# Last stage of a four-block vision kernel: sums of the second channel block on ScalarE, pooling weights on ScalarE, score's first product by rstd

**Profile.** How to read it: one execution, slowest core, us unless ns; L and a number is a source line. 1 busy time by engine, 2 the same in 40 slices (tenths; PEclk the granted TensorE clock), 3 DMA queues, 4 the chain that set the end, 5 groups by cost and what they waited for, 6 DMA issues and landing times.

```text
span 210.4 us, 2709 instructions; the slowest of 8 cores (206.8 to 210.4 us)
## 1 busy us (share of the span) xinstructions
PE 189.5 (90%) x969; PEld 91.7 (44%) x969; DVE 138.1 (66%) x267; ACT 110.6 (53%) x214; POOL 35.3 (17%) x27
## 2 busy tenths in 40 slices
PE   7299959999899999999999989799998986997793
PEld 2169535565323235445434432132435675643341
DVE  2541495899674434679953969946667726579994
ACT  2111514468588934459998995664950702045700
POOL 4000654479900300000000000003700000000000
PEclk9759979999999999999999999999999999999699
DMA  6998963041000000000000000000000000000002
GB/s 140 267 293 167 283 227 98 3 109 44 5 1 0 3 0 0 0 0 0 3 0 3 0 0 0 0 2 0 5 0 0 0 0 3 0 0 3 0 0 100
DMA packets 4042, 9.25 MB, mean 44 GB/s; under 512 B 893, under 2 KB 2173, under 8 KB 3646
## 3 DMA queue, kind: packets, MB, share of 16 engines
q1 hardware_dynamic: 3774, 8.56, 15.1%
q0 software_dynamic: 256, 0.52, 1.0%
HBM read 6.96 MB, written 0.52 MB: 36 GB/s over the span
## 4 chain that ended last, share of the span: by engine, by line
PE 62%; DVE 18%; ACT 12%; DMA 3%; issue 3%; SPq 1%; POOL 1%; DVEq 0%; POOLq 0%
PE PSB L1252 13%; PE PSB L1686 5%; PE PSB L1278 4%; PE PSB L1326 4%; PE PSB L1387 4%; PE PSB L1376 3%; DMA X<-in_x 3%; ACT BIG L502 3%; PE PSB L1610 3%; PE PSB L1361 3%; PE PSB L1403 2%; PE PSB L1234 2%; PE PSB L1488 2%; PE PSB L1562 2%; PE PSB L1545 2%
## 5 line engine op out<-in xcount | busy, mean ns | idle before, releaser
L1234 PE MATMUL PSB<-WARM 128*128 128x512 f16 x84 | 23.1, 427 | 1.5 <-DVE EPS L721 1.5
L817 DVE TENSOR_REDUCE NEGMAX<-PSB 128x2 f32<-128x512 f32 x32 | 20.2, 679 | 2.1 <-PE PSB L1361 1.9
L425 ACT ACTIVATE BIG<-PSB 128x512 f32<-128x512 f32 x32 | 17.3, 598 | 4.0 <-PE PSB L1376 3.8
L712 POOL MEMSET BIG<- 128x5780 f32 x1 | 4.9, 4914 | 72.1 <-PE PSB L1545 72.1
L1234 PEld LDWEIGHTS PSB<-WARM 128*128 128x128 f16 x84 | 8.8, 112 | 12.5 <-issue 5.0
L1361 PE MATMUL PSB<-KST,QST 96*128 96x256 f16 x64 | 11.6, 273 | 1.2 <-DVE NEGMAX L817 0.6
L1686 PE MATMUL PSB<-BIG,WDS 128*128 128x512 f32 x22 | 11.4, 681 | 1.1 <-ACT WDS L641 1.1
L1376 PE MATMUL PSB<-QST,KST 98*128 98x512 f16 x32 | 11.4, 383 | 0.6 <-ACT BIG L425 0.4
L1278 PE MATMUL PSB<-XDS,WK 128*96 128x256 f32 x32 | 9.3, 436 | 2.4 <-DVE XDS L801 2.4
L1361 PEld LDWEIGHTS PSB<-KST,QST 96*128 96x128 f16 x64 | 5.5, 97 | 9.4 <-DVE NEGMAX L817 4.7
L671 POOL TENSOR_TENSOR BIG<-IPXD,BIG 128x1152 f32<-128x1152 f32 x2 | 5.4, 2710 | 20.0 <-DMA BIG<-in_cw 20.0
(11 more groups left out here) (256 smaller groups left out, 387.0 us busy)
## 6 DMA issues: line engine op xcount, KB each, us to landing
WIDE<-in_wide SPq DMA_DIRECT2D x1, 1536.0 KB
BIG<-in_cw SPq DMA_DIRECT2D x1, 1152.0 KB, 16.3
X<-in_x SPq DMA_DIRECT2D x4, 256.0 KB, 4.8
WDS<-in_wds SPq DMA_DIRECT2D x1, 1024.0 KB, 9.4
QST<-QH SPq DMA_DIRECT2D x16, 64.0 KB, 2.1
SQUARE<-in_square SPq DMA_DIRECT2D x1, 556.5 KB
WKV<-in_wkv SPq DMA_DIRECT2D x1, 512.0 KB, 11.1
QST<-QL POOLq DMA_DIRECT2D x8, 64.0 KB, 2.1
```

What stands on the lines that cost most here:

```text
L425: e.activation(PROB[:, 8 * u + n, :], bank(f"st{u}_{n}")[:, :], ACT.Exp).then_inc(*act_a.step(f"p{u}_{n}"))
L817: e.tensor_reduce(NEGMAX[:, u, 2 * n:2 * n + 2], bank(f"s{u}_{n}")[:, :].rearrange("p (t k) -> p t k", t=2), AX.X, ALU.max, negate=True).t ...
L1234: e.matmul(PSB[k][:, :], WARM[:, 0:P], WARM[:, :], start=True, stop=True)
```

**Timings so far.**

- median of 3 runs: 212.44 us
- profiled execution, its own time: 212.28 us
- span of its slowest core (core 5): 210.4 us
- spans of all cores: 206.8 to 210.4 us
- PE / DVE / ACT / POOL busy on core 5: 90% / 66% / 53% / 17%
- mean granted clock, core 5 / the others: 0.966 / 0.973 to 0.981
- `out` products to the last output add, core 5: 181.3 to 207.9 us

**Computes.**

```python
x = x + L0(_gn(x)); x = x + L1(_gn(x))
x = x + L2(_gn(x))             # L2: channel attention, then proj_w @ out + proj_b
x = x + L3(_gn(x))             # the stage that the change acts on

def _gn(v):                    # 32 groups of 8 channels: (v - m) / sqrt(s + eps)
    ...
def L3(x, w1, b1, w2, b2):     # kernels 1, 3, 5, 7, 9, 11, 13
    gap = jnp.mean(x, axis=(2, 3))
    hmid = relu(einsum('bc,ec->be', gap, w1) + b1)
    s = relu(einsum('be,ce->bc', hmid, w2) + b2)
    q_s = clip(floor(s), 0, 5); q_b = q_s + 1
    pools = stack([maxpool_same(x, k) for k in KERNELS], axis=2)
    return (s - q_s) * pools[q_b] + (q_b - s) * pools[q_s] + x
```

**Modification.** TensorE starts the second block's `out` banks with identity times x, ahead of the attention's small products. ScalarE makes both the sum and the sum of squares of that block from PSUM (Identity and Square with the bias, each with a running sum). VectorE's two adds for that block are gone, and so are its three weight operations: the weights are |k-1-s| turned into 1-|k-1-s| by two ScalarE operations for windows 0 to 4, and by three more for 5 and 6. The scaling of the means by rstd on ScalarE becomes a VectorE product of w1 with the unscaled means, and w1's product takes rstd as its moving operand. GpSimd prepares one row of window numbers far ahead.

```diff
 # ScalarE
-                squares(3, 1, half, act_l, dve_d.at(f"x3_1_{half}"), OTHER[:, hs(half)], JUNK[:, 1, hs(half)])
+                for n, (f, label) in enumerate(((ACT.Identity, "gn_sum"), (ACT.Square, "gn_sq"))):
+                    e.wait_ge(*pe_d.at(f"out_1_{half}"))
+                    e.activation(UNREAD[:, 2 * half + n], bank(f"out_1_{half}")[:, :], f, bias=BE[:, 1:2],
+                                 accum_out=PART[3][:, 1, half, n:n + 1]).then_inc(*act_l.step(f"{label}3_1_{half}"))
             group_rstd(3, act_l, dve_l)
...
-            for cc in range(CC):
-                e.activation(GAP[:, cc:cc + 1], GAP[:, cc:cc + 1], ACT.Copy, scale=GR[:, cc:cc + 1]).then_inc(*act_l.step(f"gap3_{cc}"))
+            e.activation(C1[:, :], GN[3][1][:, 0, 0:1], ACT.Copy, scale=GR[:, 0:1]).then_inc(*act_l.step("shift"))
+            e.activation(GR1[:, :], GR[:, 0:1], ACT.Identity, bias=EPS[:, 1:2]).then_inc(*act_l.step("gr1"))
             # hm3, ident, sc as before
...
-            # shift, gr1, c1 here
-            e.wait_ge(*dve_l.at("weights"))
-            e.wait_ge(*act_l.at("c1"))
+            e.wait_ge(*act_l.at("sc"))
+            e.activation(OFF[:, 0:5], WINDOW[:, 0:5], ACT.Abs, bias=SC[:, 0:1]).then_inc(*act_l.step("off"))
+            e.wait_ge(*act_l.at("off"))
+            e.activation(WKP[:, 0:5], OFF[:, 0:5], ACT.Relu, bias=EPS[:, 1:2], scale=-1.0).then_inc(*act_l.step("weights"))
+            e.wait_ge(*act_l.at("weights"))
             diagonals(1)
+            # past4, weight6, c1, weight5: four one-column operations
             # c0, then diagonals(2, 3), base0, base1, diagonals(4, 5, 6) as before
 # GpSimd
+            e.tensor_scalar(WINDOW[:, :], RISE, -1.0, None, ALU.add).then_inc(*pool_s.step("window"))
 # VectorE
+                if l == 3:      # behind gn_var3
+                    e.wait_ge(*dve_l.at("gap3"))
+                    e.tensor_tensor(W1G[:, :, :], W1S[:, :, 16:32], GAP[:, :].unsqueeze(2).broadcast_to([P, CC, 16]), ALU.mult).then_inc(*dve_l.step("w1g"))
...
             pair_columns()
-            block_attended(1, 0)
             three_columns(0)
             three_columns(1)
-            block_attended(1, 1)
             pair_rows()
-            totals(3, dve_l, act_l)
             three_rows(0)
-            group_variance(3, dve_l, pe_l)
+            totals(3, dve_l, act_l)
             three_rows(1)
+            group_variance(3, dve_l, pe_l)
             wider_columns(2)
             wider_rows(2)
-            # wait for sc, then rise, fall, weights
 # TensorE
+            with_input(0)       # out_1_0: mat("ident") x X[:, 1, hs(0)], start=True, stop=False
             # products PAT_0, PAT_1
+            with_input(1)       # the same for out_1_1
             # products WE_0, WE_1, be, then the out products; those of out_1 add to their banks
...
-            e.wait_ge(*act_l.at("gap3_1"))
+            e.wait_ge(*act_l.at("gn_rstd3"))
+            e.wait_ge(*dve_l.at("w1g"))
             for cc in range(CC):
-                mm = e.matmul(s[0:16, 0:1], W1S[:, cc, 16:32], GAP[:, cc:cc + 1], start=(cc == 0), stop=(cc == 1))
+                mm = e.matmul(s[0:16, 0:1], W1G[:, cc, :], GN[3][3][:, cc:cc + 1], start=(cc == 0), stop=(cc == 1))
```

More of the change, by code:

```diff
@@ L74 @@
     "act_pool":
-        "gn_sq3_0_0 gn_sq3_0_1 gn_sq3_1_0 gn_sq3_1_1 gn_ln3 gn_rstd3 gap3_0 gap3_1 hm3 ident sc shift gr1 c1 dg1 c0 dg2 "
-        "dg3 base0 base1 dg4 dg5 dg6 c6",
+        "gn_sq3_0_0 gn_sq3_0_1 gn_sum3_1_0 gn_sq3_1_0 gn_sum3_1_1 gn_sq3_1_1 gn_ln3 gn_rstd3 shift gr1 hm3 ident sc off "
+        "weights dg1 past4 weight6 c1 weight5 c0 dg2 dg3 base0 base1 dg4 dg5 dg6 c6",
     "dve_setup":
@@ L95 @@
         "pb0 pbi0 ps7 pd1 pm1 pq1 pd21 ln_var3_1 pb1 pbi1 xnt4 xnt5 rb gram0 gram1 t1_1 ab aclip amax aok anan arow afill "
[1 row of a table removed]
[1 row of a table added]
     "dve_pool":
-        "hp h0 h1 vp gn_mv3 v0 gn_gm3 gn_gm23 gap3 gn_var3 v1 t2 p2 rise fall weights t3 p3 t4 p4 t5 p5 t6 p6_1 p6_0 w6_0 "
-        "o0 o1",
+        "hp h0 h1 vp v0 gn_mv3 v1 gn_gm3 gn_gm23 gap3 gn_var3 w1g t2 p2 t3 p3 t4 p4 t5 p5 t6 p6_1 p6_0 w6_0 o0 o1",
     "pool_setup":
-        "kst ones wc0 wc1 wcl0 wcl1 psum0 xs pooled hb",
+        "kst ones wc0 wc1 wcl0 wcl1 psum0 xs pooled hb window",
     "pool_prep":
@@ L127 @@
 banks("gn2=4 xnT0=0 xnT1=1 xnT2=2 xnT3=3 gram0=6 gram1=7 T1_0=0 T1_1=1 A=2 R0=4 R1=5 PAT_0=3 PAT_1=0 WE_0=1 WE_1=2 be=3")
-banks("out_0_0=6 out_0_1=7 out_1_0=0 out_1_1=4 gn3=5 w1=5 w2=5 acc_0=1 acc_1=2")
+banks("out_1_0=6 out_1_1=7 out_0_0=0 out_0_1=4 gn3=5 w1=5 w2=5 acc_0=1 acc_1=2")
 class Steps:
@@ L252, in program @@
         POOLED = [part(n * HP * WP, HP, WP) for n in range(5)]
-        OTHER = part(12288, N)
         HB, PH = part(8192, HP, W), part(8192 + HP * W, H, W // 2)
@@ L257, in program @@
         JUNK = QST[:, :, :, :].rearrange("p s h n -> p (s h n)").bitcast(f32)[:, 0:CC * N].rearrange("p (c n) -> p c n", n=N)
+        UNREAD = QST[:, :, :, :].rearrange("p s h n -> p (s h n)").bitcast(f32)[:, CC * N:2 * CC * N].rearrange("p (a n) -> p a n", n=HALF)
         DG = WDS[:, :, :, :].rearrange("p c a n -> p (c a n)")[:, 0:KPOOL * P].rearrange("p (k n) -> p k n", n=P)
         SCALED_IDENT = sb("SCALED_IDENT", [P, P])
-        WRISE, WFALL, WKP = (sb(n, [P, KPOOL]) for n in ("WRISE", "WFALL", "WKP"))
+        W1G = sb("W1G", [P, CC, 16])
+        WINDOW, OFF, WKP = (sb(n, [P, KPOOL]) for n in ("WINDOW", "OFF", "WKP"))
         SC, GR1, C0, C1, C6 = (sb(n, [P, 1]) for n in ("SC", "GR1", "C0", "C1", "C6"))
@@ L629, in _ @@
             e.activation(SC[:, :], bank("w2")[:, 0:1], ACT.Relu, bias=col("w2_b", 0)).then_inc(*act_l.step("sc"))
[L631 to L634, removed]
-            e.wait_ge(*dve_l.at("weights"))
-            e.wait_ge(*act_l.at("c1"))
+            e.wait_ge(*act_l.at("sc"))
+            e.wait_ge(*pool_s.at("window"))
+            e.activation(OFF[:, 0:5], WINDOW[:, 0:5], ACT.Abs, bias=SC[:, 0:1]).then_inc(*act_l.step("off"))
+            e.wait_ge(*act_l.at("off"))
+            e.activation(WKP[:, 0:5], OFF[:, 0:5], ACT.Relu, bias=EPS[:, 1:2], scale=-1.0).then_inc(*act_l.step("weights"))
+            e.wait_ge(*act_l.at("weights"))
             def diagonals(*windows):
@@ L643, in _ @@
             diagonals(1)
+            e.activation(OFF[:, 5:6], WINDOW[:, 4:5], ACT.Relu, bias=SC[:, 0:1]).then_inc(*act_l.step("past4"))
+            e.activation(WKP[:, 6:7], WINDOW[:, 5:6], ACT.Relu, bias=SC[:, 0:1]).then_inc(*act_l.step("weight6"))
+            e.activation(C1[:, :], C1[:, :], ACT.Copy, scale=-2.0).then_inc(*act_l.step("c1"))
+            e.wait_ge(*act_l.at("weight6"))
+            e.activation(WKP[:, 5:6], WKP[:, 6:7], ACT.Identity, bias=OFF[:, 5:6], scale=-2.0).then_inc(*act_l.step("weight5"))
             e.activation(C0[:, :], WKP[:, 0:1], ACT.Identity, bias=GR1[:, :], scale=GR[:, 0:1]).then_inc(*act_l.step("c0"))
             diagonals(2, 3)
+            e.wait_ge(*act_l.at("c1"))
             e.wait_ge(*act_l.at("c0"))
@@ L649, in _ @@
                  .then_inc(*act_l.step(f"base{half}"))
+            e.wait_ge(*act_l.at("weight5"))
             diagonals(4, 5, 6)
@@ L715, in _ @@
             e.memset(HB, LOWEST).then_inc(*pool_s.step("hb"))
+            e.wait_ge(*pool_s.at("hb"))
+            e.tensor_scalar(WINDOW[:, :], RISE, -1.0, None, ALU.add).then_inc(*pool_s.step("window"))
         @block.vector
@@ L740, in totals @@
             def totals(l, dve, act):
-                e.wait_ge(*dve.at(f"x{l}_1_1") if l == 1 else (dve_b.at("x2_1_1") if l == 2 else dve_d.at("x3_1_1")))
+                e.wait_ge(*dve.at(f"x{l}_1_1") if l == 1 else (dve_b.at("x2_1_1") if l == 2 else dve_d.at("x3_0_1")))
                 e.wait_ge(*act.at(f"gn_sq{l}_1_1"))
@@ L1139, in _, with block_attended @@
             e.wait_ge(*pool_s.at("hb"))
[L1141 to L1145, removed]
+            def block_attended(half):
+                e.wait_ge(*pe_d.at(f"out_0_{half}"))
+                e.scalar_tensor_tensor(out=inner(0, half), in0=image(bank(f"out_0_{half}")[:, :]), scalar=BE[:, 0:1], in1=image(X[:, 0, hs(half)]),
+                                       op0=ALU.add, op1=ALU.add, accum_out=PART[3][:, 0, half, 0:1]).then_inc(*dve_d.step(f"x3_0_{half}"))
             x0, x1 = POOLED[0], POOLED[1]
@@ L1176, in wider_rows @@
                 e.tensor_tensor(POOLED[k % 5][:, 1:1 + H, 1:1 + W], HB[:, 0:H, :], HB[:, 2:2 + H, :], ALU.max).then_inc(*dve_l.step(f"p{k}"))
-            block_attended(0, 0)
-            block_attended(0, 1)
+            block_attended(0)
+            block_attended(1)
             pair_columns()
-            block_attended(1, 0)
             three_columns(0)
             three_columns(1)
-            block_attended(1, 1)
             pair_rows()
+            three_rows(0)
             totals(3, dve_l, act_l)
-            three_rows(0)
+            three_rows(1)
             group_variance(3, dve_l, pe_l)
-            three_rows(1)
```

(10 more changed lines are left out.)

**Forecast.** TensorE's 22 pooling products, released by the chain from group sums to weights, were taken to set the end. A first diagonal 1.0 us earlier, plus a little from the clock, capped at about 1.5 us by VectorE, gave 211.3 us, range 210.4 to 212.4.

**Effect.** Change in run time: -0.46%.

Twenty executions of each kernel: the median went from 213.03 us (lowest 211.82) to 211.60 us (lowest 210.96). One execution of the kernel before took 231.98 us, and the ratio leaves it out as a slow one. That ratio is 0.9954, with a 95% interval of 0.9933 to 0.9974, so by it the change takes about 1.0 us off, and the interval reaches from 0.55 to 1.4 us; the two medians lie 1.43 us apart, at the far end of that interval.

The account below looks back on a forecast made before the run.

Parts of the forecast that it names:

- TensorE's pooling products set the end before: Slowest core's tail: 22 pooling products run from 195.79 us without a break for 11.42 us, then a 0.7 us VectorE add.
- What releases them is the chain from the group sums through rstd and score to the weights: Ahead of pooling: this chain ends in the first diagonal at 195.14 us; the change is worth what leaves it.
- The identity products for x stick out by 0.5 us: TensorE: four products of about 0.44 us fall into waits of about 0.6 us, about 0.25 us sticking out at either place.
- the sums are ready within 0.1 us of before: Second block's group sums: pass exchange about even; 0.5 us of identity products against some 0.4 us of wait removed.
- The scalings of the means, 0.48 us, leave the chain: Score: the two scalings of the means, 0.48 us together, no longer stand in the chain.
- Three weight operations on VectorE, 0.6 us with the handovers, become two of about 0.25 us on ScalarE without one: Weights, between score and first diagonal: 0.6 us on VectorE, handover both ways included, becomes two ScalarE operations of about 0.25 us.
- The first diagonal comes about 1.0 us earlier: Start of the first diagonal, which releases the pooling products: about 1.0 us earlier from the sums, score and weights terms.
- VectorE runs about 0.9 us ahead and caps the whole at about 1.5 us: VectorE's pooling: rid of two adds and three weight operations, about 0.9 us ahead; its own chain caps the gain at 1.5 us.
- Shorter idle stretches may spare TensorE some of the low clock: Around the pooling products' start, 0.63 of the clock granted: shorter idle stretches might add a little more gain.
- The rival cause of the full clock: Experiments' rival: identity products, filling waits some 17 us ahead of pooling, keep TensorE's clock up; no chance given.

Follow-up runs that it names:

- the sums' part alone: Kernel before with x added on TensorE, both second-block sums by ScalarE from PSUM, two VectorE adds gone; ratio 1.0048, median 235.29 us against 233.93.
- weights and score alone: Changed kernel without identity products, x and second block's sums again on VectorE and ScalarE, score and weights as changed; median 232.94 us against 233.93.

**Why the prediction was right in sign and size, with several of its terms off.**

What happened: the tail of the kernel, from the attention logits to the last add, became 1.42 us shorter on the median core (33.33 to 31.91 us), in two halves. VectorE, freed of two adds and three small weight operations, finishes its pooling chain 0.72 us earlier. And TensorE's 22 pooling products take 9.8 us in place of 11.4 because on seven of eight cores their clock no longer falls to 1.2 GHz; of these 1.6 us another 0.70 shortens the kernel, since VectorE then sets the end. The split depends a little on the order: at the low clock the change gave 0.5 to 0.7 us, and the clock then gave the rest. That second half comes from shorter waits of TensorE ahead of pooling: seven more warm-up products in those waits, and nothing else, took the old kernel's tail from 33.33 to 32.65 us; seven fewer took the new one's from 31.91 to 32.8 us.

The forecast of 211.3 us was 1.1 us below the 212.44 us of three executions; twenty put the kernel before at 213.03 and the changed one at 211.60. By the ratio, 0.9954, the result lies just within 0.5%, which the prediction had given a chance of 0.42, while it gave 0.49 to more than 0.5%; the interval covers both.

Point by point:

- *TensorE's pooling products set the end before, and a VectorE add follows.* Right: on the slowest core they ran 11.4 us without a break, and the last add waited 0.6 us for them.
- *What releases them is the chain from the group sums through rstd and score to the weights.* This reading was wrong. The three weight operations stood on VectorE behind its two pooling passes for kernel 5, and the score, ready at 194.05 us, waited about 0.5 us for the second of them. The chain of waits of the kernel before, core 5 (start us, us, what), goes over these passes and not over rstd and score, and the timeline below it shows the score, the first weight operation and the last add:

```profile
192.15 1.24 DVE BIG L1169
...
193.41 1.23 DVE BIG L1176
...
194.64 0.14 DVE WRISE L1193
```

```profile
193.79 0.26 ACT L629 ACTIVATE SC<-PSB,FIRST 128x1 f32<-128x1 f32 x1 [0.24 <-PE PSB L1678]
...
194.55 0.22 DVE L1193 TENSOR_SCALAR WRISE<-SQUARE,SC 128x7 f32<-128x7 f32 x1
...
207.24 0.69 DVE L1216 TENSOR_TENSOR OA<-OA,PSB 128x512 f32<-128x512 f32 x1 [0.60 <-PE PSB L1686]
```

- *The identity products for x stick out by 0.5 us.* Right: the `out` products start 0.47 us later with the change, and 0.47 us later when those products alone were added to the old kernel.
- *Two ScalarE passes against one VectorE add and one pass are even, and a wait of 0.4 us behind pooling work goes, so the sums are ready within 0.1 us of before.* This step failed: they are 0.25 us later. The two passes did take 1.46 us, as much as an add and a pass. But from TensorE's last `out` product (taken as the start of the warm-up products behind it) to ScalarE's start there are still 0.20 us (189.32 to 189.52 on core 2), where the old kernel had 0.37 (188.28 to 188.65 on core 5). Hardly 0.2 us came back, not 0.4, because part of the old wait was the handover itself.
- *The scalings of the means, 0.48 us, leave the chain.* The size was right: from rstd to score 1.92 us became 1.39. They count in full only because the weights no longer wait for VectorE: before, about 0.5 us of a faster score would have gone into the wait just shown.
- *Three weight operations on VectorE, 0.6 us with the handovers, become two of about 0.25 us on ScalarE without one.* These two figures give 0.1 us; to reach the forecast 1.0 us this part has to bring about 0.5, and the prediction doesn't say from where. Measured, 1.35 us from score to first diagonal became 0.96. But not for the handover: with the sums moved to ScalarE and the weights left on VectorE, which then came ahead of the score, the old way took 0.89 us, less than the new one. So the gain of 0.39 us is the wait behind VectorE's pooling pass, which the prediction hadn't named. The two operations on five columns start 0.33 us apart, not 0.25; the second waits for the first. The Trainium skill, "ScalarE: Activation LUTs", section "Table sets: the hidden batching unit", says that cheap functions such as abs are in every set of tables, so that they cost no table load; the trace agrees: the Abs operation starts 0.30 us after the score's, and no load stands between.
- *The first diagonal comes about 1.0 us earlier.* 0.68 us: 0.25 later, 0.53 and 0.39 earlier. This was the term that carried the sum, and a third of it didn't come.
- *VectorE runs about 0.9 us ahead and caps the whole at about 1.5 us.* 0.72 us, and the cap turned out to be the result: the tail gained 1.42 us. The two parts of the change need each other here. With the sums' part alone VectorE came out 0.22 us ahead, since it waited for a later score; with weights and score alone 0.24; with both 0.72, of which 0.38 is its earlier start on the wider windows and 0.34 the operations it no longer does among them.
- *Shorter idle stretches may spare TensorE some of the low clock: a little more.* The mechanism was right and the term mis-sized: it is 0.70 us, half of the tail's gain. The forecast of 1.0 us from an earlier first diagonal plus a little for the clock gave 211.3 us; the true terms are 0.7 and 0.7. Too much in one and too little in the other nearly cancelled, so that the time came out so close is partly luck.

The rival cause of the full clock, the identity products some 17 us ahead of pooling, fell: without them, with weights and score alone, all four cores at full clock kept it; with them and fewer warm-ups, all eight cores lost it. The Trainium skill, "TensorE: Matmul & The Clock Gate", section "A second HAM failure mode: psum-queue depth-cycling", tells of a kernel whose short idle times between groups of products are enough to make the clock fall and rise again. The trace agrees: the old kernel's four waits, none above 1.07 us, were followed by 1.2 GHz on all eight cores, on one of them from 2 us ahead of pooling.

What stays open: the traces show 1.42 us less in the tail, and the medians of twenty executions lie 1.43 us apart, while their ratio gives 1.0 us (0.55 to 1.4). Nor do the runs tell whether the sum of TensorE's waits counts or the last one, since the two went together. The time is that of the slowest of eight cores, and one core of the profiled execution still lost the clock in pooling and gained only 0.7 us; how often the slowest one is of that kind wasn't measured. At the full clock VectorE is the later engine: its chain of pooling passes of 1.23 us each is what a next change has to shorten.

**What to carry to other kernels.**

Before valuing a change that moves work behind or ahead of a row of products, add up TensorE's waits ahead of the row and look at the granted clock in it: here waits of 2.6 us in all went with 11.4 us for 22 products, and waits of 1.5 to 1.7 us with 9.8 to 9.9. Then ask whether what releases a row also stands behind unrelated work on its engine: here 0.5 us of the old kernel's way to the first diagonal was such a wait. Ask too who sets the end if the products run at the full clock, as only the part down to that next engine is gained. A few products that compute nothing, added or taken away, separate this share from all others in one run.

**What the runs showed of the hardware that I had not expected.**

- The clock's fall isn't certain at a given wait: with waits of 2.1 us two of six cores lost it, with 1.5 to 1.7 us one of twelve, with 2.6 and more eleven of twelve. Cores that run the same instructions fall at different moments, from 19 to 21.5 us after the mark before the change, so one core of one trace doesn't tell.
- Cores at 0.81 of the full clock throughout a tail, a value between the two levels. With the same kernel, the chain from the logits to the sums took 17.8 us there against 15.66 us at full clock, and 22 pooling products 11.8 us against 10.0. On such cores the identity products for x cost more: the `out` products start 8.68 us from the mark with them and 7.46 without, 1.22 us later in place of 0.47, and every kernel that had them took a longer median time on these chips than the kernel before (by 1.4 to 1.7 us). The changed kernel itself wasn't timed there, so whether it gains on such a chip is open. The Trainium skill, "TensorE: Matmul & The Clock Gate", section "Seeing it yourself", tells of a limiter at 13/16 of the clock, which is 0.8125, for a whole die once three of its cores run dense products. The value agrees; that it is the whole die doesn't. In the run with weights and score alone, cores 5 and 6 of one die show in the same stretch, 60 to 80 us from each core's own start (us, PE busy and count, granted clock, DMA share, GB/s; core 5 first):

```profile
60.00:80.00 20.00, 20.00 (x116) 1.00 0.00 1
...
60.00:80.00 20.00, 19.91 (x116) 0.81 0.01 1
```

Core 4 was like core 5, and core 7 like core 6. And in the profiled executions of the kernels before and after, all eight cores ran the same program with mean clocks of 0.966 to 0.989, so none was held at 0.81.
